# Mixture-of-experts tail of a graph network: expert results added to the output by accumulating DMAs instead of a combination pass

## The edit

Routed rows are sorted by choice first and then by expert: there are 16 regions (REGIONS), eight for the first choices and eight for the second, and ranks are counted for each of them. A routed row carries three numbers more (ROW = 259: the features, the node's number, both shares), so it is 1036 bytes long instead of 1024. x3 is no tensor of its own any more but the first NPAD rows of the output itself, which the layer before stores and route reads. plan_tiles gives each half HALF = 106 tiles, SLOTS = 212 in all; tiles that no region needs go to rows of padding. Padding rows carry the numbers of spare output rows behind the real ones (SPARE = 24 tiles), which SP fills with zeros.

In experts VectorE adds the bias as before (into full), waits until the scatter that used this y buffer four tiles ago has landed, takes the token numbers out of the loaded rows, and multiplies by the share (into y). POOL then adds the 128 rows to the output by one indirect DMA with compute_op add. Up to four are in flight; within one choice no node comes twice, and between the two choices POOL waits for all of the first. SP loads the next tile when y is made, and stores nothing. combine is gone, and so are y_rows, places and shares.

```diff
-SLOTS = -(-(2 * NT + NX) // 4) * 4
+TURN = 4
+HALF = NT + NX
+SLOTS = 2 * HALF
+assert SLOTS % TURN == 0
+REGIONS = 2 * NX
+ROW = D + 3
+PAD_ROW = REGIONS * REG
+SPARE = REGIONS + NX
...
-                                                         f.xn[:, p, i, 0:D], None).then_inc(scattered[p], 16)
+                                                         f.xn[:, p, i, :], None).then_inc(scattered[p], 16)
...
-                    chain(op, 5)
-                    v.tensor_tensor(mask[:, :, :], chosen[:, 0, :, :], chosen[:, 1, :, :], ALU.add).then_inc(mask_made, 1)
+                    op.then_inc(mask_made, 1)
...
-                    for k in range(2):
-                        op = v.tensor_tensor(placed[:, k, :, :], rank[:, :, :], chosen[:, k, :, :], ALU.mult)
-                    chain(op, 7 + T)
...
+                    chain(v.tensor_tensor(placed[:, :, :, :], rank[:, :, :, :], chosen[:, :, :, :], ALU.mult), 6 + T)
...
+                    dve.wait_ge(e2_made, b + 1)
+                    chain(v.tensor_scalar(share[:, 0, :], share[:, 1, :], 1.0, None, ALU.add), 8 + T)
+                    chain(v.reciprocal(share[:, 0, :], share[:, 0, :]), 9 + T)
+                    chain(v.tensor_tensor(share[:, 1, :], share[:, 1, :], share[:, 0, :], ALU.mult), 10 + T)
                     dve.wait_ge(rows_gone, b + 1)
+                    v.tensor_copy(f.xn[:, p, :, D:D + 1], c.node[:, bass.ds(b * T, T)].rearrange("p (t o) -> p t o", o=1))
+                    v.tensor_copy(f.xn[:, p, :, D + 1:], share[:, :, :].rearrange("p k t -> p t k"))
                     v.tensor_copy(place[:, p, :], place_f[:, :, :].rearrange("p k t -> p (k t)")).then_inc(place_made, 1)
-                    chain(v.tensor_copy(c.places_f[:, bass.ds(b * 2 * T, 2 * T)], place_f[:, :, :].rearrange("p k t -> p (k t)")), 9 + T)
-
-                    dve.wait_ge(e2_made, b + 1)
-                    chain(v.tensor_scalar(share[:, 0, :], share[:, 1, :], 1.0, None, ALU.add), 10 + T)
-                    chain(v.reciprocal(share[:, 0, :], share[:, 0, :]), 11 + T)
-                    chain(v.tensor_tensor(share[:, 1, :], share[:, 1, :], share[:, 0, :], ALU.mult), 12 + T)
-                    v.tensor_copy(c.shares[:, bass.ds(b * 2 * T, 2 * T)], share[:, :, :].rearrange("p k t -> p (k t)"))
...
                         pe.wait_ge(mask_made, b + 1)
-                        tokens = mask[:, :, :].rearrange("p t e -> p (t e)")
-                        t.matmul(c.bank[3][:, 0:T * NX], before[:, :], tokens, start=True, stop=True)
...
                 v.memset(zeros[:, :], 0.0)
-                chain(v.tensor_copy(next_i[:, :], c.next_row[:, :]))
+                chain(v.memset(pad_rows[:, :, :], 0.0))
+                v.tensor_scalar(pad_rows[:, :, D], c.node[:, 0:SPARE], float(NPAD), None, ALU.add)
+                v.tensor_copy(next_i[:, :], c.next_row[:, :]).then_inc(pads_made, 1)
...
-                sp.wait_ge(dv, 1)
-                at = nc.values_load_multi_w_load_instructions(next_i[0:1, 0:NX], engines=[mybir.EngineType.SP], min_val=0, max_val=NX * REG - P)[1]
-                for e in range(NX):
-                    nc.sync.dma_start(c.routed[bass.ds(at[e], P), :], zeros[:, :]).then_inc(padded, 16)
-                sp.wait_ge(padded, 16 * NX)
+                sp.wait_ge(pads_made, 1)
+                nc.sync.dma_start(c.out[NPAD:, :].rearrange("(n p) d -> p n d", p=P), zeros[:, :].rearrange("p (o d) -> p o d", o=1).broadcast_to([P, SPARE, D])).then_inc(padded, 16)
+                nc.sync.dma_start(c.routed[PAD_ROW:, :].rearrange("(n p) r -> p n r", p=P), pad_rows[:, REGIONS:, :]).then_inc(padded, 16)
+                for half in range(2):
+                    at = nc.values_load_multi_w_load_instructions(next_i[0:1, half * NX:(half + 1) * NX], engines=[mybir.EngineType.SP], min_val=0, max_val=PAD_ROW - P)[1]
+                    for e in range(NX):
+                        nc.sync.dma_start(c.routed[bass.ds(at[e], P), :], pad_rows[:, half * NX + e, :]).then_inc(padded, 16)
+                sp.wait_ge(padded, 16 * (REGIONS + 2))
...
-                def store(tile, q):
-                    sp.wait_ge(y_made, 2 + tile + 1)
-                    sp.sem_inc(passed, 1)
-                    nc.sync.dma_start(c.y_rows.rearrange("(s p) d -> p s d", p=P)[:, bass.ds(tile, 1), :], y[:, q:q + 1, :]).then_inc(stored[q], 16)
...
-                        sp.wait_ge(turned, turn * R + q + 1)
+                        sp.wait_ge(y_made, 2 + turn * R + q + 1)
                         sp.sem_inc(passed, 1)
                         load(row[q], q)
-                        store(turn * R + q, q)
+
+            @block.gpsimd
+            def _(pool):
+                def add_rows(tile, q):
+                    pool.wait_ge(y_made, 2 + tile + 1)
+                    pool.sem_inc(passed_pool, 1)
+                    nc.gpsimd.indirect_dma_start(c.out, bass.IndirectOffsetOnAxis(ap=token[:, q:q + 1], axis=0),
+                                                 y[:, q, :], None, compute_op=ALU.add).then_inc(scattered[q], 16)
+
+                with pool.Fori(0, change) as turn:
+                    for q in range(R):
+                        add_rows(turn * R + q, q)
+                for q in range(seconds):
+                    add_rows(change * R + q, q)
                 for q in range(R):
-                    store((rounds - 1) * R + q, q)
+                    pool.wait_ge(scattered[q], 16 * (change + (1 if q < seconds else 0)))
+                for q in range(seconds, R):
+                    add_rows(change * R + q, q)
+                with pool.Fori(change + 1, rounds) as turn:
+                    for q in range(R):
+                        add_rows(turn * R + q, q)
                 for q in range(R):
-                    sp.wait_ge(stored[q], 16 + 16 * rounds)
+                    pool.wait_ge(scattered[q], 16 * rounds)
...
-                def finish(turn, q):
+                def finish(turn, q, choice, first):
                     tile = turn * R + q
-                    dve.wait_ge(stored[q], 16 + 16 * turn)
                     dve.wait_ge(down, tile + 1)
-                    v.tensor_tensor(y[:, q, :], c.bank[4 + q % 2][:, 0:D], now[:, q, B1:], ALU.add).then_inc(y_made, 1)
-
-                def work(turn, final):
-                    expert = experts_of(turn * R + 2, R - 2 if final else R, mybir.EngineType.DVE)
+                    v.tensor_tensor(full[:, q % 2, :], c.bank[4 + q % 2][:, 0:D], now[:, q, B1:], ALU.add).then_inc(full_made, 1)
+                    if not first:
+                        dve.wait_ge(scattered[q], 16 * turn)
+                        dve.sem_inc(passed, 1)
+                    v.tensor_copy(token[:, q:q + 1], xs[:, q, D:D + 1])
+                    dve.wait_ge(full_made, tile + 1)
+                    v.tensor_scalar(y[:, q, :], full[:, q % 2, :], xs[:, q, D + 1 + choice:D + 2 + choice], None, ALU.mult).then_inc(y_made, 1)
+
+                def work(turn, since, first, final):
+                    ahead = experts_of(turn * R + 2, R - 2 if final else R, mybir.EngineType.DVE)
                     for q in range(R):
                         if not (final and q >= R - 2):
-                            prepare(turn * R + q + 2, (q + 2) % R, expert[q])
-                        finish(turn, q)
+                            prepare(turn * R + q + 2, (q + 2) % R, ahead[q])
+                        finish(turn, q, 0 if q < since else 1, first)
 
...
-                with dve.Fori(0, rounds - 1) as turn:
-                    work(turn, False)
-                work(rounds - 1, True)
+                work(0, R, True, False)
+                with dve.Fori(1, change) as turn:
+                    work(turn, R, False, False)
+                work(change, seconds, False, False)
+                with dve.Fori(change + 1, rounds - 1) as turn:
+                    work(turn, 0, False, False)
+                work(rounds - 1, 0, False, True)
 
...
-        c.x_in, c.x1, c.x2, c.x3 = w["x"], dram("x1", [NPAD, D]), dram("x2", [NPAD, D]), dram("x3", [NPAD, D])
+        c.x_in, c.x1, c.x2 = w["x"], dram("x1", [NPAD, D]), dram("x2", [NPAD, D])
+        c.out, c.x3 = out, out[0:NPAD, :]
...
-        with nc.cleanup_on_exit():
-            combine(nc, c, out)
```

210 lines of the change are left out of this document (71 added, 139 removed).

## The computation

```python
gate_logits = x_flat @ Wg + bg + bias
topk_vals, topk_idx = jax.lax.top_k(gate_logits, TOP_K)      # 2 of 8 experts
topk_w = jax.nn.softmax(topk_vals, axis=-1)
combine = (jax.nn.one_hot(topk_idx, NUM_EXPERTS, dtype=x.dtype) * topk_w[..., None]).sum(axis=1)
h = jax.nn.relu(jnp.einsum('td,edh->teh', x_flat, W1) + b1)  # 256 -> 512
y = jnp.einsum('teh,ehd->ted', h, W2) + b2                   # 512 -> 256
out = jnp.einsum('ted,te->td', y, combine)
...
x = x + _L1_ffn_ref(_layernorm(x, axis=-1)[None], ...)[0]
```

## Where the time went without the edit

| | |
|---|---|
| median of 3 runs | 7445.99 us (7442.69 to 7450.76) |
| the profiled execution | 7435.86 us |
| its span, first to last instruction | 7434.0 us |
| TensorE busy | 4836.5 us, 65% |
| VectorE busy | 4468.5 us, 60% |
| POOL (GpSimd) busy | 3683.1 us, 50% |
| ScalarE busy | 2411.3 us, 32% |
| granted TensorE clock, mean | 0.698 of full speed |

### Its profile

One profiled execution on the slowest core, in us unless ns is written; L12 is line 12 of the kernel. 1 busy time (PEld: TensorE's weight loads), 2 busy tenths in 40 slices (PEclk: granted clock), 3 DMA queues, 4 the chain that ended last, 5 costly groups with the idle time before them and its releaser, 6 DMA issues. The chain is left out here.

```text
span 7434.0 us, 106240 instructions
## 1 busy us (share of the span) xinstructions
PE 4836.5 (65%) x22087; PEld 3505.2 (47%) x22088; DVE 4468.5 (60%) x16092; ACT 2411.3 (32%) x5002; POOL 3683.1 (50%) x3771
## 2 busy tenths in 40 slices
PE   6576777777775588766566666666666225699950
PEld 5354555555553355445434334333343124699940
DVE  5576776776767667645566666666666644333333
ACT  4333333333332144323333333233232334232310
POOL 0777777777773100011177777777777026100036
PEclk8555555555555799878777777777777655899975
DMA  4222222222223421134344444444434553222236
GB/s 131 65 58 59 59 58 59 58 59 59 58 59 86 123 73 69 62 113 148 106 108 107 108 108 107 108 107 108 108 107 108 155 177 130 68 69 68 68 120 193
DMA packets 509954, 704.93 MB, mean 95 GB/s; under 512 B 118788, under 2 KB 388549, under 8 KB 509541
## 3 DMA queue, kind: packets, MB, share of 16 engines
q0 software_dynamic: 152560, 385.59, 20.1%
q1 hardware_dynamic: 345309, 307.17, 13.3%
q10 hardware_dynamic: 11776, 9.46, 0.4%
HBM read 547.90 MB, written 153.98 MB: 94 GB/s over the span
## 5 line engine op out<-in xcount | busy, mean ns | idle before, releaser
L687 POOL DMA_INDIRECT ea_rows<-a_table,ea_src_now x1664 | 1588.7, 955 | 650.5 <-issue 495.5
L687 POOL DMA_INDIRECT eb_rows<-b_table,eb_src_now x1664 | 1586.2, 953 | 565.5 <-issue 470.7
L934 PE MATMUL bank<-ea_msg,ea_hot 128*128 128x136 f32 x3328 | 1135.9, 497 | 86.0 <-DVE ea_msg L811 83.9
L934 PE MATMUL bank<-eb_rows,eb_hot 128*128 128x257 f32 x3328 | 1066.9, 457 | 83.5 <-DVE eb_hot L815 82.2
L934 PEld LDWEIGHTS bank<-ea_msg,ea_hot 128*128 128x128 f32 x3328 | 881.2, 330 | 207.0 <-issue 104.2
L833 DVE TENSOR_TENSOR b_sums<-b_sums,bank 128x257 f32 x1664 | 704.2, 423 | 246.1 <-PE bank L934 177.0
L833 DVE TENSOR_TENSOR a_sums<-a_sums,bank 128x136 f32 x1664 | 491.0, 295 | 390.8 <-PE bank L934 340.3
L934 PEld LDWEIGHTS bank<-eb_rows,eb_hot 128*128 128x128 f32 x3328 | 583.9, 213 | 270.2 <-issue 111.1
L2236 POOL DMA_INDIRECT co_y<-y_rows,co_place x196 | 191.8, 978 | 871.0 <-DVE co_place L2244 810.5
L815 DVE TENSOR_SCALAR eb_hot<-ramp_row,eb_place,eb_weight 128x128 f32<-128x128 f32 x1664 | 578.3, 370 | 22.7 <-ACT eb_weight L857 22.7
L1542 POOL TENSOR_TENSOR x_hp<-x_hp,hp_b_out 128x1792 f32<-128x1792 f32 x14 | 55.4, 3955 | 1042.8 <-DMA x_hp<-x 1042.8
(11 more groups left out here) (492 smaller groups left out, 8254.3 us busy)
## 6 DMA issues: line engine op xcount, KB each, us to landing
ea_rows<-a_table,ea_src_now POOLq DMA_INDIRECT x1664
eb_rows<-b_table,eb_src_now POOLq DMA_INDIRECT x1664
ex_xs<-routed SPq DMA_DIRECT2D x204, 128.0 KB, 2.0
y_rows<-ex_y SPq DMA_DIRECT2D x204, 128.0 KB, 1.7
swt<-st_swt SPq DMA_DIRECT2D x14, 1792.0 KB, 6.5
hp_swt<-swt SPq DMA_DIRECT2D x14, 1792.0 KB, 11.8
b_table<-hp_rows SPq DMA_DIRECT2D x14, 903.0 KB, 6.2
hf_h<-b_table SPq DMA_DIRECT2D x14, 903.0 KB
```

Source lines behind the costliest of these rows:

```text
L687: nc.gpsimd.indirect_dma_start(rows[:, p, s, :], None, table, bass.IndirectOffsetOnAxis(ap=src_now[:, p, s:s + 1], axis=0)).then_inc(gathe ...
L934: nc.tensor.matmul(ring[k % Q][:, 0:width], hot[:, k // Q % 2, k % Q, :], rhs, start=True, stop=True).then_inc(summed, 1)
```

## Forecast, written ahead of the run

TensorE was taken to bound the experts' stage (99% busy, full clock), with a separate combination of POOL gathers behind it. The terms summed to -177.0 us, from a median of 7446 to 7269; range 7220 to 7385.

## Timing with the edit

New time over old: 0.9776, so faster.

| | before | after |
|---|---|---|
| median us (lowest to highest, runs) | 7446.11 (7442.69 to 7450.76, 4) | 7279.01 (7276.93 to 7283.38, 4) |
| profiled execution / its span | 7435.86 / 7434.0 | 7283.38 / 7281.6 |

The ratio is 0.9776, with an interval of 0.9759 to 0.9793: 167 us less.

A forecast was written before the change was run, and what follows sets the result against it.

The forecast's parts named there:

- Combination, -270.6: End of the kernel: all gathers, additions, stores and waits behind the experts' last addition go, -270.6 us.
- The tail, +5: After the last expert tile: one scatter's multiplication, issue, landing and addition in memory, +5 us (4 to 8).
- Eight more tiles, +30.6: Experts' stage: 212 tiles instead of 204, two more turns of 15.30 us each, +30.6 us.
- the turn's boundary, +24: Head of each expert turn: finish's new steps delay VectorE's load of expert numbers, 0.45 us over 53 turns, +24 (10 to 35).
- The loads, +16: Experts' stage: SP's loads wait for the multiplication, so TensorE waits 0.1 us on 159 tiles, +16 (0 to +67).
- The accumulating scatter, 0: Experts' stage: 212 indirect DMAs on POOL stay hidden, even at two or three times the plain landing, 0 us.
- The plan, +14: Plan of the tiles: SP waits for the memset, then stores zeros and pads, whose landing ends the stage, +14 (+7 to +23).
- Routing, +4: Routing: shares come ahead of the places, and rows of 1036 bytes may land later, mostly hidden, +4 us.
- Upstream, 0: Stages before the routing's first scatter, untouched by the diff: no time change predicted, 0 us.
- 1: Experts' stage: scatters collide with the loads, which land near 2.8 us or later, giving 7320 to 7367; chance 0.17.
- 3: Experts' stage: TensorE with short waits loses the full clock, costing 55 us, 7324; chance 0.10.
- Rival 2: Experts' stage: scatters become the bound, VectorE waits for them, slower than before from 4.87 us a scatter; chance 0.13.

The follow-up runs named there:

- The extra multiplication: The kernel after, with the last step of finish (the multiplication by the share) done twice in every tile: 7288.25 us, ratio 0.9786.
- the plain one: The kernel after, with plain scatters that overwrite the output's rows instead of accumulating ones: 7254.98 us, ratio 0.9735.

## Looking back

### Why the prediction was right, and where it was wrong

The sign, the mechanism and the range hold, and 7269 is 10 below the measured 7279.01. But that comes of errors against each other.

- *Combination, -270.6.* Right: all of it is gone. *The tail, +5:* 12.4, so the forecast was 7.4 too low. The last addition ends at 7269.23, the last scatter starts at 7270.60 and lands by its row 3.9 later, at 7274.5; I had 2.4 for the landing and 1 for the rest, and the rest is 7.1, in which the profile shows nothing.
- *Eight more tiles, +30.6, and the turn's boundary, +24.* The first is right as a count of two turns. In the second the place was right (the wait ahead of the hidden layer, 0.33 to 0.68, not 0.8) and the size wrong: the new steps don't count in full. That VectorE's load of the numbers runs beside the last of them is argued from the shorter wait behind one step more (1.96). A turn grew by 0.32, 53 of them are +17. The bound that I had named for this case was 10.
- *The loads, +16.* The step that failed. The wait is there, with the order of events that I described, but TensorE waits for a load only 5 times, 2.2 us in all. I had the load late by 0.04 before anything was in its way; by the trace the load lands 0.22 ahead of its transpose on three tiles of four (median), and as a transpose that waits starts 0.10 behind the landing, there is 0.1 of room. And of the 0.2 that I gave to a landing in the scatter's way there is half: the median is 2.1, and few come near the 2.7. The extra multiplication shows how little room was left: 0.27 more, and TensorE waits 75 times.
- *The accumulating scatter, 0.* Right, shown by the plain one; it costs POOL 1.66 where I wrote 1.
- *The plan, +14.* 16.1, with SP as the one that decides. But I had it bound by the bytes of its stores; it is the queue: the memset of 5.24 with 1.24 ahead of it, then 4.66 and 16 x 0.73 of issuing. VectorE's chain took 20.1, at the upper bound. Which price for rows of 1036 bytes is right, the plan doesn't show, as it doesn't wait for them.
- *Routing, +4.* -0.4. POOL now waits for the landing of a batch (13 times, 32.7 us in all) and no longer for the places, as I had said that it nearly did.
- *Upstream, 0.* Missed altogether: +43.3 in the two spans, about +26 by the means of the starts. I took it that what a diff doesn't touch keeps its time.

So with 26 for upstream the sum reads -177 + 26 (upstream) + 7 (tail) + 2 (plan) - 24 (experts) - 4 (routing) = -170, against -167.

Of the rivals, 1 didn't come about (landings of 2.1 in the median, 2.7 at most), nor 3 (clock 1.00). Rival 2 was one step away: with one scatter in flight it is the result.

VectorE's copies do hold POOL up, as far as these rows tell, by a little less than they overlap with its scatter. The scatter at 6809.51 starts 0.27 before the end of the copy of 0.82 at 6808.96 and takes 1.69; the one at 6820.96, with VectorE idle, takes 1.55. With one in flight the scatter at 6901.46 starts 0.68 before the end of the copy at 6901.32 and takes 2.10, the one at 6912.14, with VectorE idle, 1.56. So the prices are 0.14 and 0.54, both times 0.13 less than the overlap; over the traces, 149 scatters of the kernel after and 118 of the other lie like the first and the third. If POOL waits until the copy ends and no longer, 0.82 is the most that this can cost here. The Trainium skill, "SBUF — State Buffer", under "A bandwidth-pool intuition that's wrong (but worth ruling out)", has GpSimd wait for its descriptors until VectorE's copy ends, which the trace agrees with. I had taken the difference of its two durations, 2.5, as a fixed price a scatter, and argued against it from the earlier trace rows; but VectorE's large rows there are TENSOR_TENSOR and TENSOR_SCALAR, so that row says little of copies. The Trainium skill, "DMA: Bandwidth & Descriptors", under "Two DMAs through the same engine are not ordered", on read-modify-write packets that overlap in a queue, is not tested by any run here: a landing of 3.9 and a scatter each 3.73 leave hardly any overlap between scatters.

### What to carry to other kernels

A scatter that accumulates in memory can replace a whole combining stage if its engine is idle and several buffers let it run behind; count its landing and the issuing engine's restart (5.1 us a tile here, one at a time) against the time of a tile before relying on fewer. An instruction that stalls a queue for registers belongs ahead of the work that has slack, not behind it: moving it gave 28 us (32 in the stage's span), more than the 17 that the new steps had cost. And after any change look first at the stages that it doesn't touch; only then hold the rest against the sum.

### What the runs showed of the hardware

- An accumulating indirect scatter of 128 rows of 1 KB takes POOL 1.66 us and lands in 3.9; a plain one in the same place takes 1.07 and lands in 2.5. It keeps the DMA engines busier for the same bytes: a share of 0.44 against 0.22 at 68 GB/s, in 128 packets of 1 KB where the plain one has 32 of 4 KB.
- A copy of VectorE (128x1284 f32, 0.82 us) that overlaps the start of such a scatter lengthens it: by 0.14 us at 0.27 of overlap, by 0.54 at 0.68.
- One at a time, it comes to 5.12 us: 4.2 of landing and about 1 until POOL's next one starts.
- VectorE's load of four numbers into registers leaves it idle for 2.3 us (1.96 with one step more ahead of it, so part of the load seems to run beside what is queued ahead).
- A VectorE memset of 6216 f32 columns takes 5.24 us, and a DMA issue of SP 0.33 in the experts' loads but 4.66 for 1 MB in rows of 1036 bytes.
- The same gathers on the same data take 942 ns at least in some programs and 952 in others, by edits far away from them: 31 us over the two stages in the mean, with the cause open.
